# Local attention layers: values stationary in column tiles for a pair of heads, probabilities divided on GpSimd ahead of their transposes

**Profiler page.** One profiled execution on the slowest core, in us unless ns is written; L12 is line 12 of the kernel. 1 busy time (PEld: TensorE's weight loads), 2 busy tenths in 40 slices (PEclk: granted clock), 3 DMA queues, 4 the chain that ended last, 5 costly groups with the idle time before them and its releaser, 6 DMA issues.

```text
span 4014.8 us, 54754 instructions
## 1 busy us (share of the span) xinstructions
PE 3303.9 (82%) x20027; PEld 2107.4 (52%) x20027; DVE 2179.5 (54%) x5506; ACT 2094.9 (52%) x4342; POOL 395.0 (10%) x318
## 2 busy tenths in 40 slices
PE   6999999998766588787887887878858888278888
PEld 4666666665444266464564664655633333146665
DVE  3666666664333464664756646647537665743332
ACT  3545545453344366565674656656725667144333
POOL 1000000000000120221211202112111110000000
PEclk9999999998877798998989989989868999688888
DMA  2000000000000000000000000000012110000000
GB/s 60 13 7 9 13 7 13 7 7 11 27 17 9 28 1 17 12 17 12 1 17 12 1 22 7 17 9 6 1 21 33 28 26 3 5 27 3 3 1 27
DMA packets 41585, 55.60 MB, mean 14 GB/s; under 512 B 6653, under 2 KB 35081, under 8 KB 40425
## 3 DMA queue, kind: packets, MB, share of 16 engines
q1 hardware_dynamic: 41032, 51.64, 4.9%
q10 hardware_dynamic: 288, 0.46, 0.1%
HBM read 41.41 MB, written 0.52 MB: 10 GB/s over the span
## 4 chain that ended last, share of the span: by engine, by line
PE 37%; DVE 12%; ACT 11%; issue 7%; POOL 0%; SPq 0%; ACTq 0%; DMA 0%; DVEq 0%; POOLq 0%
PE psum L1969 3%; PE psum L1283 3%; ACT shared L2414 3%; PE psum L263 3%; PE psum L283 3%; DVE shared L2215 2%; PE psum L2035 2%; PE psum L2011 2%; PE psum L2047 2%; ACT shared L2400 2%; PE psum L1231 2%; PE psum L1990 2%; PE psum L2025 1%; DVE shared L2229 1%; PE psum L2049 1%
## 5 line engine op out<-in xcount | busy, mean ns | idle before, releaser
L2414 ACT ACTIVATE shared<-shared 128x128 f32<-128x128 f32 (+1 forms) x768 | 380.5, 498 | 99.5 <-DVE shared L2254 98.7
L2249 DVE CUSTOM_DVE_ANT_0 shared<-psum,const 128x128 f32<-128x128 f32 (+1 forms) x768 | 204.3, 303 | 296.0 <-PE psum L2027 279.2
L845 ACT ACTIVATE shared<-psum 128x512 f32<-128x512 f32 (+1 forms) x256 | 139.8, 546 | 369.0 <-PE psum L656 369.0
L2423 ACT ACTIVATE shared<-psum 128x384 f32<-128x384 f32 x384 | 186.1, 485 | 275.2 <-PE psum L2035 274.8
L742 DVE CUSTOM_DVE_ANT_0 shared<-psum,shared 128x1024 f32<-128x1024 f32 (+1 forms) x256 | 243.3, 988 | 129.3 <-PE psum L636 127.4
L1380 DVE TENSOR_REDUCE shared<-psum 128x1 f32<-128x1024 f32 (+1 forms) x256 | 243.6, 986 | 103.3 <-PE psum L1231 99.5
L1473 ACT ACTIVATE shared<-psum 128x512 f32<-128x512 f32 (+1 forms) x448 | 228.5, 568 | 92.4 <-PE psum L1242 92.0
L636 PE MATMUL psum<-shared 64*128 64x512 f32 (+1 forms) x1024 | 253.6, 531 | 12.7 <-DVE shared L735 11.7
L1900 POOL TENSOR_TENSOR shared<-shared,minus_half 128x16 f32<-128x16 f32 x48 | 139.0, 2895 | 1267.0 <-DVE shared L2232 1267.0
L1969 PE MATMUL psum<-shared 128*128 128x512 f32 x384 | 226.9, 722 | 41.2 <-DVE shared L2215 34.8
L656 PE MATMUL psum<-ident,shared 128*128 128x128 f32 (+1 forms) x1664 | 242.3, 281 | 11.6 <-DVE shared L757 10.9
(11 more groups left out here) (326 smaller groups left out, 6967.5 us busy)
## 6 DMA issues: line engine op xcount, KB each, us to landing
shared<-in_lqkv SPq DMA_DIRECT2D x6, 1536.0 KB, 6.9
shared<-shared SPq DMA_DIRECT2D x366, 25.0 KB
shared<-in_w SPq DMA_DIRECT2D x32, 193.0 KB, 2.4
shared<-in_mask_i SPq DMA_DIRECT2D x4, 800.5 KB, 4.6
shared<-in_ctx SPq DMA_DIRECT2D x4, 768.0 KB
shared<-in_lwo SPq DMA_DIRECT2D x6, 512.0 KB, 4.2
shared<-in_w1e SPq DMA_DIRECT2D x18, 129.0 KB, 2.1
shared<-in_w2e SPq DMA_DIRECT2D x18, 128.0 KB, 2.2
```

The lines of the kernel that those rows point to most:

```text
L2414: out = act.activation(k.l_probs[:, h % 4, o:o + w], k.l_masked[:, h % 4, c:c + w], ACT.Exp, bias=k.l_nmax[:, h % 4, t:t + 1], scale=k.l_r ...
```

**Timings so far.**

- time, median of 3: 4017.7 us (4010.01 to 4028.26)
- profiled execution: 4016.65 us, span 4014.8 us
- TensorE (PE) busy: 3303.9 us, 82% of the span
- VectorE (DVE) busy: 2179.5 us, 54%
- ScalarE (ACT) busy: 2094.9 us, 52%
- GpSimd (POOL) busy: 395.0 us, 10%

**Reference program.**

```python
for i in range(6):
    x = attn_layer(shift_tokens(x), Wqkv[i], q_scale[i], k_scale[i], Wo[i]) + x
    x = ffn_layer(shift_tokens(x), ln_g[i], ln_b[i], W1[i], b1[i], W2[i], b2[i]) + x

def attn_layer(x, Wqkv, qs, ksc, Wo):          # 16 heads of 64, fp32
    q, k, v = split_heads(x @ Wqkv)
    q, k = rotary(l2norm(q) * qs), rotary(l2norm(k) * ksc)
    sim = einsum('bhwie,bhwje->bhwij', q, look(k)) * 8.0
    sim = where(mask, -finfo.max, sim)          # key j of query i: i - 32 <= j <= i
    attn = softmax(sim, -1)
    out = einsum('bhwij,bhwje->bhwie', attn, look(v))
    return merge_heads(out) @ Wo
```

**Change tried.** The probabilities are divided while they still have the queries on the partitions: VectorE takes the reciprocals of the sums for a pair of heads, and GpSimd multiplies the probabilities of the pair by them in place, ahead of the transposes, which now follow three steps behind the scores instead of two. The output passes hold the values of a head as weights, the two heads of a pair in the two halves of the columns, and move the transposed probabilities (256 columns for the first block of keys, 128 for the second); so the output comes out transposed, ScalarE copies it for each pair, and the later transposes of the outputs are gone with the division on VectorE. `l_probs` has eight buffers instead of four, `l_pTs` four instead of two, `l_oT` two instead of one. The powers that GpSimd computes for the norms are put between the divisions.

```diff
-    def layer(i, sequences):
-        for n in sequences:
+    def divided(i, n, h):
+        pair = (i * (NB * LH) + (n * LH + h)) // 2
+        pool.wait_ge(k.l_inv_ready, pair + 1)
+        for o, w, t in ((0, K0, 0), (S + P - K1, K1, 1)):
+            probs = k.l_probs[:, h % 8:h % 8 + 2, o:o + w]
+            out = pool.tensor_tensor(probs, probs, k.l_inv[:, pair % 2, t, :, None].to_broadcast([P, 2, w]), ALU.mult)
+        out.then_inc(k.l_norm, 1)
+
+    def layer(i, last):
+        for step in range(0, LAYER_HEADS + 2, 2):
+            n, h = divmod(step, LH)
+            if n < NB - 1 and h == 12:
+                rotated(i, n + 1, 1)
+            if step >= 2:
+                divided(i, *divmod(step - 2, LH))
+            if n < NB - 1 and h == 4:
+                rotated(i, n + 1, 0)
+        if not last:
             for t in range(2):
-                rotated(i, n, t)
-
-    layer(0, [0])
+                rotated(i, NB, t)
+
+    for t in range(2):
+        rotated(0, 0, t)
     for i in range(0, DEPTH - 1):
-        layer(i, range(1, NB + 1))
-    layer(DEPTH - 1, range(1, NB))
+        layer(i, False)
+    layer(DEPTH - 1, True)
...
-        def out_T(n, t, g):
-            pe.wait_ge(k.l_norm, i * (4 * NB) + 4 * (n + 1) + FREE)
-            pe.wait_ge(k.l_tr, i * L_TR + epi_at(n, t, g) + FREE)
-            for c in range(4):
-                out = pe.transpose(k.bank(7)[:, c * P:(c + 1) * P],
-                                   k.l_o[:, n % 2, t, (4 * g + c) * P:(4 * g + c + 1) * P], k.ident[:])
-            out.then_inc(k.l_tr_psum, 1)
...
-            pe.wait_ge(k.l_tr, i * L_TR + epi_at(n, 1, 1) + 1 + FREE)
+            pe.wait_ge(k.l_oT_ready, i * (NB * LH // 2) + (n + 1) * (LH // 2) + FREE)
             for c in range(INNER // P):
-                out = pe.matmul(bank[:, 0:S], k.l_wo[:, c, :], k.l_oT[:, c, :], start=(c == 0),
+                out = pe.matmul(bank[:, 0:S], k.l_wo[:, c, :], k.l_oT[:, n % 2, c, :], start=(c == 0),
...
         def probs_T(n, h):
             H = i * (NB * LH) + (n * LH + h)
-            pe.wait_ge(k.l_exp, H + 1 + FREE)
+            pe.wait_ge(k.l_norm, H // 2 + 1 + FREE)
             pe.wait_ge(k.l_pT, H - 1 + FREE)
             for c in range(3):
-                out = pe.transpose(k.bank(2 + h % 2)[:, c * P:(c + 1) * P], k.l_probs[:, h % 4, c * P:(c + 1) * P],
+                out = pe.transpose(k.bank(2 + h % 2)[:, c * P:(c + 1) * P], k.l_probs[:, h % 8, c * P:(c + 1) * P],
                                    k.ident[:])
             out.then_inc(k.l_pT_psum, 1)
 
         def output(n, h):
             H = i * (NB * LH) + (n * LH + h)
-            pe.wait_ge(k.l_pT, H + 1 + FREE)
+            pe.wait_ge(k.l_pT, H + 2 + FREE)
             if h == 0:
                 pe.wait_ge(k.l_v, i * (2 * NB) + 2 * (n + 1) + FREE)
-            if h % 4 == 0:
-                pe.wait_ge(k.l_norm, i * (4 * NB) + (4 * n + h // 4) + FREE)
-            v, o, c, s = slice(h * LD, (h + 1) * LD), k.bank(4), (h % 4) * LD, n % 2
-            pe.matmul(o[:, c:c + LD], k.l_pTs[:, h % 2, 0, :], k.l_vt[:, s, 0, v], start=True, stop=True)
-            pe.matmul(o[:, S + c:S + c + LD], k.l_pTs[:, h % 2, 1, :], k.l_vt[:, s, 0, v], start=True, stop=False)
-            pe.matmul(o[:, S + c:S + c + LD], k.l_pTs[:, h % 2, 2, :], k.l_vt[:, s, 1, v], start=False, stop=True)\
-              .then_inc(k.l_pv, 1)
+            pe.wait_ge(k.l_oT_ready, H // 2 + FREE)
+            for block in range(2):
+                for a in range(2):
+                    v, o = slice((h + a) * LD, (h + a + 1) * LD), k.bank(4)[a * LD:(a + 1) * LD, :]
+                    if block == 0:
+                        pe.matmul(o[:, 0:S], k.l_vt[:, n % 2, 0, v],
+                                  k.l_pTs[:, (h + a) % 4, 0:2, :].rearrange("p c q -> p (c q)"), start=True, stop=False)
+                    else:
+                        out = pe.matmul(o[:, P:S], k.l_vt[:, n % 2, 1, v], k.l_pTs[:, (h + a) % 4, 2, :],
+                                        start=False, stop=True)
+            out.then_inc(k.l_pv, 1)
...
-        for step in range(LAYER_HEADS + 3):
+        for step in range(LAYER_HEADS + 4):
             n, h = divmod(step, LH)
             if n < NB and h % 2 == 0:
                 scores(n, h)
-
-            if step >= 3 and step % 4 != 3:
-                output(*divmod(step - 3, LH))
-            if 2 <= step < LAYER_HEADS + 2:
-                probs_T(*divmod(step - 2, LH))
+            if 3 <= step < LAYER_HEADS + 3:
+                probs_T(*divmod(step - 3, LH))
+            if step >= 5 and step % 2 == 1:
+                output(*divmod(step - 5, LH))
...
-            if 1 <= n < NB:
-                if h in (6, 7, 10, 11):
-                    out_T(n - 1, h // 10, h % 2)
-                if h == 13:
-                    out_projection(n - 1)
+            if 1 <= n < NB and h == 13:
...
-        out_T(NB - 1, 0, 0)
-        if not last:
-            qk(NB, 0, 0)
-        out_T(NB - 1, 0, 1)
-        out_T(NB - 1, 1, 0)
-        out_T(NB - 1, 1, 1)
+            if step == LAYER_HEADS + 1 and not last:
+                qk(NB, 0, 0)
...
-        def divided(n, g):
-            dve.wait_ge(k.l_pv, i * (NB * LH) + (n * LH + 4 * g + 4) + FREE)
-            dve.reciprocal(k.l_inv[:], k.l_sums[:, :, 4 * g:4 * g + 4]).then_inc(k.l_inv_ready, 1)
-            dve.wait_ge(k.l_inv_ready, i * (4 * NB) + (4 * n + g + 1))
-            dve.tensor_tensor(k.l_o[:, n % 2, :, 4 * g * LD:(4 * g + 4) * LD].rearrange("p t (h d) -> p t h d", d=LD),
-                              k.bank(4)[:].rearrange("p (t h d) -> p t h d", t=2, d=LD),
-                              k.l_inv[:, :, :, None].to_broadcast([P, 2, 4, LD]), ALU.mult).then_inc(k.l_norm, 1)
+        def divided(n, h):
+            pair = (i * (NB * LH) + (n * LH + h)) // 2
+            dve.wait_ge(k.l_exp, 2 * pair + 2 + FREE)
+            dve.wait_ge(k.l_norm, pair - 1 + FREE)
+            dve.reciprocal(k.l_inv[:, pair % 2], k.l_sums[:, :, h:h + 2]).then_inc(k.l_inv_ready, 1)
...
-        for step in range(LAYER_HEADS + 4):
+        for step in range(LAYER_HEADS + 1):
             n, h = divmod(step, LH)
-            if step >= 7 and (step - 7) % 4 == 0:
-                divided(*divmod((step - 7) // 4, LH // 4))
             if n < NB:
                 masked_max(n, h)
+            if step >= 2 and step % 2 == 0:
+                divided(*divmod(step - 2, LH))
...
         def exps(n, h):
             H = i * (NB * LH) + (n * LH + h)
             act.wait_ge(k.l_max_ready, H + 1)
-            act.wait_ge(k.l_pT_psum, H - 3 + FREE)
+            act.wait_ge(k.l_pT_psum, H - 7 + FREE)
             for c, w, t, o in ((0, K0, 0, 0), (K0, K1, 1, S + P - K1)):
-                out = act.activation(k.l_probs[:, h % 4, o:o + w], k.l_masked[:, h % 4, c:c + w], ACT.Exp,
+                out = act.activation(k.l_probs[:, h % 8, o:o + w], k.l_masked[:, h % 4, c:c + w], ACT.Exp,
                                      bias=k.l_nmax[:, h % 4, t:t + 1], scale=k.l_rnq[:, n % 2, t, h:h + 1],
                                      accum_out=k.l_sums[:, t, h:h + 1])
...
         def copy_probs(n, h):
             H = i * (NB * LH) + (n * LH + h)
             act.wait_ge(k.l_pT_psum, H + 1 + FREE)
-            act.wait_ge(k.l_pv, H - 1 + FREE)
-            act.activation(k.l_pTs[:, h % 2], k.bank(2 + h % 2)[:, 0:3 * P].rearrange("p (c q) -> p c q", q=P), ACT.Copy)\
+            act.wait_ge(k.l_pv, H // 2 - 1 + FREE)
+            act.activation(k.l_pTs[:, h % 4], k.bank(2 + h % 2)[:, 0:3 * P].rearrange("p (c q) -> p c q", q=P), ACT.Copy)\
                .then_inc(k.l_pT, 1)
+
+        def outputs(n, h):
+            pair = (i * (NB * LH) + (n * LH + h)) // 2
+            act.wait_ge(k.l_pv, pair + 1 + FREE)
+            act.activation(k.l_oT[:, n % 2, h // 2, :], k.bank(4)[:, 0:S], ACT.Copy).then_inc(k.l_oT_ready, 1)
...
-        for step in range(LAYER_HEADS + 2):
+        for step in range(LAYER_HEADS + 5):
             n, h = divmod(step, LH)
-            if step >= 2:
-                copy_probs(*divmod(step - 2, LH))
+            if step >= 6 and step % 2 == 0:
+                outputs(*divmod(step - 6, LH))
+            if 3 <= step < LAYER_HEADS + 3:
+                copy_probs(*divmod(step - 3, LH))
...
-         l_vt=[2, 2, INNER], l_masked=[4, K0 + K1], l_max=[4, 2], l_nmax=[4, 2], l_probs=[4, 3 * P], l_sums=[2, LH],
-         l_pTs=[2, 3, P], l_inv=[2, 4], l_o=[2, 2, INNER], l_oT=[INNER // P, S]),
+         l_vt=[2, 2, INNER], l_masked=[4, K0 + K1], l_max=[4, 2], l_nmax=[4, 2], l_probs=[8, 3 * P], l_sums=[2, LH],
+         l_pTs=[4, 3, P], l_inv=[2, 2, 2], l_oT=[2, INNER // P, S]),
```

More of the change, by code:

```diff
@@ L462, in setup_gpsimd @@
 def setup_gpsimd(pool, k):
-    for sem in (k.l_rn, k.a_fill):
+    for sem in (k.l_rn, k.l_norm, k.a_fill):
         pool.sem_inc(sem, FREE)
@@ L503, in setup_vector @@
     for sem in (k.scores_taken, k.out_ready, k.ln_done, k.fill_ready, k.moe_acc, k.l_hT, k.l_tab, k.l_rot,
```

(45 more changed lines are left out.)

**Forecast.** TensorE was taken to set the pace in the six layers. About 180 us of its work and up to 60 of waits saved, less 90 given back, made net 150 us: 3868 us, from 3765 to 3985.

**After the run.**

| | before | after |
|---|---|---|
| time, median of 4 | 4013.86 us (4005.91 to 4028.26) | 4096.2 us (4093.78 to 4105.37) |
| profiled execution | 4016.65 us | 4094.2 us |
| the six layers, first projection to last residual | 1638.6 us | 1705.0 us |

What follows compares the result with a forecast made beforehand.

Steps and rivals of the forecast that it cites:

- the step that gave back 90 us for waits and clock: Division ahead of the probabilities' transposes: GpSimd delayed by its powers, little TensorE work as cover, lower clock when idle; 90 us lost.
- The prediction's sentence on the other side: Rival: each of 192 pairs waits 1.3 us for GpSimd, 250 us against a gain of 240; 4028 us; slower 0.13.
- 60 us of waits to be saved: TensorE's idle time before the outputs' transposes (36.8 us) and part of the first output pass's 75.7 us; up to 60.
- 180 us of TensorE's work: In the layers: output passes in column tiles save 127 us, dropped transposes of the outputs about 50; together about 180.
- The price of the column tiles: Output passes of a pair on TensorE: eight column-tile passes at 0.78 us instead of 1.44; 192 pairs save 127 us.
- The price of the division: GpSimd's division of 576 elements a lane, ahead of the probabilities' transposes: some 1.1 to 1.3 us a pair.

**Why the prediction was wrong.**

Forecast were 3868 us, faster; measured were 4096 us against 4014, slower by 2.1% (1.9 to 2.3%), and outside the range of 3765 to 3985.

**The main cause.** The division on GpSimd was put into the chain that TensorE waits for, with only three steps between a head's scores and the transposes of its probabilities. TensorE came to the transposes too early and stood idle ahead of them for 293.8 us in all, 1.53 us a pair on average, where it had no idle time ahead of them before. With the division left out the kernel took 3917.8 us; with all work kept, and the transposes and what follows them one head later, it took 3906.6 us, 2.7% below the kernel before, and the wait was 20.6 us. So the change's other parts are worth the trouble, and the place of the transposes cost some 180 to 190 us.

**What failed: the step that gave back 90 us for waits and clock.** The prediction took 90 us off its gain for what the division in the chain would cost. It saw that the powers and the steps with little other work would hold TensorE up, but took this to be mild because GpSimd is nearly idle. A low share says nothing of latency: GpSimd was busy 526 us of 1705 and waited 871 us for the reciprocals. With the division left out the same 6216 TensorE instructions of the layers were busy 1163.8 us instead of 1237.2, and TensorE idle 364.6 us instead of 467.8: of 177 us that the division costs in the layers, 103 are idle time and 73 are the same instructions taking longer, at a granted clock of 0.87 against 0.91. The term of 90 should have been about 180. The prediction's sentence on the other side, 1.3 us of waiting in each pair, 250 us, and so 4028 us, had the mechanism that came, near the 293.8 us of waiting that came, and was given too small a chance; its time was still 68 us too low, as it kept the same gain.

**What also failed: 60 us of waits to be saved.** Beside 180 us of TensorE's work the prediction counted 60 us of waits as saved. With the division left out TensorE's busy time in the layers was 1163.8 us against 1321.5 before, 158 us less, near the 180 us of work. But its idle time did not fall by up to 60 us, it rose from 317 to 365 us. TensorE's waits for VectorE's products out of PSUM, for one, rose from 50 to 98 us; the reading that TensorE, with less to do, catches up with them more often was not tried by itself. So the layers gained 1638.6 - 1528.4 = 110 us where 240 were in the sum. Forecast and result lie 216 us apart in the layers (150 us gained, 66 lost): 108 of them are these waits, 87 the term of 90, 22 the work. Either of the first two alone would have left a gain in the layers, of 42 or 63 us; together they turned the sign. The division's part is the one that the place of the transposes decides: without the division the kernel was 2.5% faster.

**What held.** The price of the column tiles: a pair's output passes start at 2244.78 and the next work at 2245.59, 0.81 us at a granted clock of 1.00, against 0.78 forecast and 1.44 before. The price of the division: 251.2 us for 192 pairs, 1.31 us each, against 1.1 to 1.3 forecast, though the 892 ns that it was read from average two shapes (512 elements a lane alone took 1.09 us). Right prices of the parts did not help, since the order in which one engine meets the other's result decided the sign.

**What the powers add.** At one place GpSimd's two powers start at 2252.36 and end at 2258.11, the reciprocals of the pair are ready at 2255.71, and the transposes start at 2259.42, after 3.66 us of idle time; a pair without powers ahead of it waited 1.82 us. In all, 36 of the 156 waits were for a division that started right behind the powers, and these were 110 of the 293 us. With the reciprocals put ahead of the next head's maximum the other waits halved, from 183 to 91 us, but those behind the powers grew to 155 us, and the kernel took 4076.7 us. So over a third of the wait came behind the powers; a kernel with the powers elsewhere was not tried.

**What to carry to other kernels.**

When work moves to another engine ahead of an in-order consumer, write down the chain from the last input to the first use with its times, and set beside it the work that the consumer has in between; here 0.2 us of reciprocal, 1.3 us of division and the wait for the next scores stood against one set of transposes of 0.55 us. Look also for what the other engine has queued ahead: two powers of 2.9 us each stood ahead of some of the divisions. If it does not fit, put the consumer a step later and pay with buffers, not with time: the same change one head later, with no buffer more than the change already had, turned +2.1% into -2.7%. Here the division in the chain was paid twice, as idle time and as slower instructions, 103 and 73 us.

**What the runs showed of the hardware.**

A short wait was followed by a lower clock at one place and not at another. Behind 1.82 us of idle time the granted clock, 1.00 in the 5 us ahead of the transposes, fell, and a pair's output passes, 0.81 us at 1.00, took 1.47 us from 2249.72 to 2251.19. Behind the same wait at 2080.74, with the same work ahead of it, the clock stayed at 1.00 and the passes took 0.81 us:

```profile
2080.74:2085.70 4.96, 4.87 (x30) 2.74 (x30) 3.90 (x15) 3.24 (x9) 1.84 (x1) 1.00 0.23 43
...
2249.24:2254.20 4.96, 4.96 (x17) 2.30 (x19) 2.97 (x8) 1.60 (x6) 1.84 (x1) 0.66 0.00 0
```

So one wait does not settle the clock; over the layers it was 0.87 with the waits, 0.91 with the division left out, and 0.93 with the transposes one head later.

GpSimd's division slowed some of VectorE's instructions beside it. One is a copy of 64x255 elements within SBUF; another is a small product with two inputs from SBUF, shown here with the division and then with the division left out:

```profile
L2196 DVE COPY shared<-rT 64x255 f32<-64x255 f32 x24 | 11.0, 457 | 0.3
...
L2249 DVE SCALAR_TENSOR_TENSOR shared<-shared 128x2 f32<-128x2 f32 x384 | 70.2, 183 | 13.3
```

```profile
L2247 DVE SCALAR_TENSOR_TENSOR shared<-shared 128x2 f32<-128x2 f32 x384 | 62.4, 163 | 13.3
```

The copy took 291 ns on average before the change, 457 with the division, 291 again with the division left out, and 375 with the transposes one head later: 12 of the 24 copies of the changed kernel ran beside a division, and these took 0.62 us each, the others 0.29. VectorE's products out of PSUM (1.29 us for two) and its reduction (1.22 us) ran beside a division at their usual length. The Trainium skill, GPSIMD Engine Reference, section 8 (Key points), has GpSimd share its SBUF interfaces with VectorE, with contention for VectorE's instructions in a two-port mode or with two inputs from SBUF. The product with two inputs agrees with that: 72 of its 384 instructions ran beside a division and took 0.27 us on average, the others 0.16; whether the copy, with one input, runs in such a mode no run here shows. In sum VectorE's busy time in the layers was 885.1 us with the division left out and 913.1 with it; it was still 912.0 with the transposes one head later, so this did not decide the time.

GpSimd multiplied 256 elements a lane in 620 ns, 2.4 ns each, where VectorE adds 1024 in 1226 ns, 1.2 ns each, fixed parts included. The Trainium skill, GPSIMD Engine Reference, section 4.1 (Engine selection), gives about twice VectorE's time for elementwise work with two inputs, and these rows agree.
